# Channel mixing on stacked high and low halves of one batch, with the stacks built by DMAs inside SBUF

**Profile.** The page is one execution under the profiler, slowest core; times in us unless marked ns, Lnnn a source line. Parts: engine busy times, 40 slices in busy tenths (PEclk is TensorE's granted clock), DMA queues, the critical chain, the costliest instruction groups (busy, mean ns, idle before and its releaser), DMA issues.

```text
span 137.3 us, 2482 instructions; the slowest of 8 cores (136.5 to 137.3 us)
## 1 busy us (share of the span) xinstructions
PE 133.2 (97%) x983; PEld 77.5 (56%) x983; DVE 89.9 (66%) x180; ACT 50.5 (37%) x85; POOL 23.5 (17%) x40
## 2 busy tenths in 40 slices
PE   6999999999999999999999999999999999999993
PEld 1567945556484656746446457456554646464562
DVE  2454999964886998998898598646570545245031
ACT  3180979586207807030953920404030103001000
POOL 3269888000020001020202022000200000000000
PEclk9999999999999999999999999999999999999999
DMA  3999999999999999709830834714053300012022
GB/s 64 216 294 295 323 287 270 281 304 288 300 343 291 275 357 269 176 4 167 226 70 0 153 69 86 130 25 149 9 88 64 136 24 0 0 45 108 0 81 76
DMA packets 6843, 21.77 MB, mean 159 GB/s; under 512 B 880, under 2 KB 1264, under 8 KB 6832
## 3 DMA queue, kind: packets, MB, share of 16 engines
q1 hardware_dynamic: 5360, 17.17, 39.9%
q0 software_dynamic: 1296, 4.33, 17.1%
q10 hardware_dynamic: 176, 0.11, 0.3%
HBM read 19.51 MB, written 2.10 MB: 157 GB/s over the span
## 4 chain that ended last, share of the span: by engine, by line
PE 81%; DVE 13%; issue 3%; ACT 1%; DVEq 0%; ACTq 0%
PE acc L859 51%; PE gat L853 7%; PE acc L883 7%; PE mix L932 4%; PE mix L915 4%; DVE w L542 3%; PE mix L1003 2%; DVE xc L724 2%; PE acc L948 2%; PE gat L948 2%; DVE act L570 1%; DVE al L585 1%; DVE xp L552 1%; ACT ah L409 1%; DVE res L662 1%
## 5 line engine op out<-in xcount | busy, mean ns | idle before, releaser
L859 PE MATMUL acc<-w,ah 128*128 128x512 f16 (+2 forms) x272 | 68.2, 367 | 0.0
L859 PE MATMUL acc<-w,al 128*128 128x512 f16 (+2 forms) x136 | 40.1, 366 | 0.0
L859 PEld LDWEIGHTS acc<-w,ah 128*128 128x128 f16 x272 | 24.6, 98 | 21.7
L542 DVE SCALAR_TENSOR_TENSOR w<-stage,w 128x1160 f16<-128x1160 f32 (+1 forms) x16 | 21.3, 1365 | 1.4 <-ACT w L394 1.4
L409 ACT ACTIVATE ah<-act 128x512 f16<-128x512 f32 x16 | 9.6, 629 | 33.4 <-DVE act L576 20.0
L859 PEld LDWEIGHTS acc<-w,al 128*128 128x128 f16 x136 | 12.7, 98 | 12.7
L394 ACT ACTIVATE w<-stage 128x1160 f16<-128x1160 f32 (+1 forms) x16 | 17.9, 1160 | 0.1
L853 PE MATMUL gat<-w,ah 128*128 128x136 f16 (+1 forms) x128 | 16.2, 223 | 0.2 <-DVE w L542 0.2
L853 PEld LDWEIGHTS gat<-w,ah 128*128 128x128 f16 x128 | 10.9, 98 | 5.5 <-DVE w L542 0.7
L915 PEld LDWEIGHTS mix<-band,xp 128*128 128x128 f16 x192 | 12.3, 105 | 1.9 <-issue 1.1
L915 PE MATMUL mix<-band,xp 128*128 128x128 f16 x192 | 12.8, 231 | 0.2 <-DVE act L570 0.2
(11 more groups left out here) (120 smaller groups left out, 139.3 us busy)
## 6 DMA issues: line engine op xcount, KB each, us to landing
stage<-w_l_dram SPq DMA_DIRECT2D x8, 580.5 KB, 11.5
stage<-w_l_dram SPq DMA_DIRECT2D x8, 580.0 KB, 11.0
res<-b_l_dram POOLq DMA_DIRECT2D x8, 512.0 KB, 6.6
res<-x_dram SPq DMA_DIRECT2D x4, 512.0 KB, 16.2
out_dram<-res SPq DMA_DIRECT2D x7, 256.0 KB, 2.5
xc<-x_conv_dram SPq DMA_DIRECT2D x3, 516.0 KB, 7.4
stage<-lora_b_dram SPq DMA_DIRECT2D x2, 512.0 KB, 5.5
xc<-x_conv_dram SPq DMA_DIRECT2D x2, 258.0 KB, 5.0
```

Of the source, the lines that this page charges most:

```text
L542: return nc.vector.scalar_tensor_tensor(out=dst, in0=full, scalar=scale, in1=high, op0=ALU.mult, op1=ALU.subtract).then_inc(done, 1)
L859: nc.tensor.matmul(sums(n, c0, c1), operand(n, a, k), w[:, k, b, c0:c1], start=(k == 0 and i == 0), stop=False)
```

**Timings so far.**

- median of 3 runs: 139.92 us (139.91 to 140.29)
- the profiled execution: its time; span of its slowest core: 139.41 us; 137.3 us
- spans of the eight cores: 136.5 to 137.3 us
- granted TensorE clock: 1.0 on every core
- busy share of the span: TensorE, VectorE, ScalarE, GpSimd: 97%, 66%, 37%, 17%
- share of the chain that ended last: TensorE, VectorE, waiting for nothing shown, ScalarE: 81%, 13%, 3%, 1%
- median time from issue to landing of a bias DMA (512 KB counted): 6.6 us

**Computes.**

```python
# x: (64 batches, 64 channels, 1024); two layers, each adds its result to x
x = x + L0_ffn(grouped_conv9(x) + context)     # layer 0: Linear 1024->1024, top-2 LoRA experts
# layer 1: a kernel mixed per batch, then channel mixing, then Linear with LoRA experts
att   = softmax(mlp(cond))                              # (64, 8)
agg_w = einsum('bk,koi->boi', att, weight[..., 0])      # a 64x64 matrix per batch
agg_b = att @ bias_k
y     = einsum('boi,bih->boh', agg_w, x) + agg_b[:, :, None]   # channel mixing
x     = x + L1_ffn(y)
```

**Patch.** Each batch e of a tile gets a stack `x1s[:, t, e, :]` that has the high half of its 64 channels on one half of the partitions and the low half on the other. `aggh` and `aggl` hold, for each batch, the 64 x 64 matrix twice, once on either half of the partitions. One matmul against `aggh` then sums (high + low) x `aggh`, and one against `aggl` sums (high + low) x `aggl`; each has 64 moving columns and the batch's own 128 x 128 stack as weights. A fill is 8 x 2 x 2 = 32 matmuls of 64 columns in place of 24 of 128. ScalarE and VectorE still make `x1h` and `x1l` on whole tiles, now in one buffer each that is used again for each tile; the GpSimd queue issues four DMAs per tile into the stack, and four more, once, that copy `aggh` and `aggl` to the other half of the partitions. The two memsets of `aggh` and `aggl` are gone.

```diff
-        aggh = sb("aggh", [P, TILES, P], F16)
-        aggl = sb("aggl", [P, TILES, P], F16)
+        aggh = sb("aggh", [P, 2, TILES, CH], F16)
+        aggl = sb("aggl", [P, 2, TILES, CH], F16)
...
-        x1h = sb("x1h", [P, TILES, L], F16)
-        x1l = sb("x1l", [P, TILES, L], F16)
+        x1h = sb("x1h", [P, L], F16)
+        x1l = sb("x1l", [P, L], F16)
+        x1s = sb("x1s", [P, TILES, 2, L], F16)
...
+        def batch_rows(e):
+            return slice(e * CH, (e + 1) * CH)
...
         (GpSimd)
-            nc.gpsimd.memset(aggh[:, :, :], 0.0).then_inc(s_agg0, 1)
-            nc.gpsimd.memset(aggl[:, :, :], 0.0).then_inc(s_agg0, 1)
...
+            def stack_x1(t):
+                for part, there in enumerate((s_x1h, s_x1l)):
+                    pool.wait_ge(there, t + 1)
+                    for e in range(2):
+                        pool.dma_start(x1s[batch_rows((e + part) % 2), t, e, :], (x1h, x1l)[part][batch_rows(e), :])\
+                            .then_inc(s_x1s[t], 16)
+
+            def stack_mixed():
+                for tab, there in ((aggh, s_aggh), (aggl, s_aggl)):
+                    for e in range(2):
+                        pool.wait_ge(there, e + 1)
+                        pool.dma_start(tab[batch_rows(1 - e), e, :, :], tab[batch_rows(e), e, :, :])\
+                            .then_inc(s_aggs, 16)
+
             def bias1(t):
-                pool.wait_ge(s_x1h, t + 1)
-                pool.wait_ge(s_x1l, t + 1)
+                stack_x1(t)
                 pool.dma_start(res[:, t, :], b_l1.partition_broadcast(P), accum_op=ALU.add).then_inc(s_x1b[t], 16)
...
             for t in range(2, TILES):
                 bias1(t - 2)
+                if t == 2:
+                    stack_mixed()
                 bias0(t)
...
         (ScalarE, x1_high; VectorE, x1_low alike)
                 act.wait_ge(s_xb[t], 16)
-                nc.scalar.activation(x1h[:, t, :], res[:, t, :], ACT.Copy).then_inc(s_x1h, 1)
+                if t:
+                    act.wait_ge(s_x1s[t - 1], 16 * 4)
+                nc.scalar.activation(x1h[:, :], res[:, t, :], ACT.Copy).then_inc(s_x1h, 1)
...
         (TensorE, mix_channels)
-                pe.wait_ge(s_x1h, t + 1)
-                pe.wait_ge(s_x1l, t + 1)
+                pe.wait_ge(s_x1s[t], 16 * 4)
                 if t == 0:
                     pe.wait_ge(s_aggl, 2)
+                    pe.wait_ge(s_aggs, 16 * 4)
...
-                        for i, (a, b) in enumerate(SPLITS):
-                            m = nc.tensor.matmul(mix[:, j * P:(j + 1) * P], (x1h, x1l)[a][:, t, j * P:(j + 1) * P],
-                                                 (aggh, aggl)[b][:, t, :], start=(i == 0), stop=(i == 2))
+                        for e in range(2):
+                            c0 = j * P + e * CH
+                            for i, part in enumerate((aggh, aggl)):
+                                m = nc.tensor.matmul(mix[:, c0:c0 + CH], x1s[:, t, e, j * P:(j + 1) * P],
+                                                     part[:, e, t, :], start=(i == 0), stop=(i == 1))
```

More of the change, by code:

```diff
@@ L133, in adaln_ffn @@
         res = sb("res", [P, TILES, L])
-        x1h = sb("x1h", [P, TILES, L], F16)
-        x1l = sb("x1l", [P, TILES, L], F16)
-        warm = x1l[:, TILES - 1, 0:HALF]
+        x1h = sb("x1h", [P, L], F16)
+        x1l = sb("x1l", [P, L], F16)
+        x1s = sb("x1s", [P, TILES, 2, L], F16)
+        warm = x1l[:, 0:HALF]
         act32 = sb("act32", [P, 2, KT, P])
@@ L176, in adaln_ffn @@
         s_tie = sem("s_tie")
-        s_agg0 = sem("s_agg0")
+        s_aggs = sem("s_aggs")
         s_nthr = sem("s_nthr")
@@ L224, in adaln_ffn @@
         s_x1l = sem("s_x1l")
+        s_x1s = [sem(f"s_x1s{t}") for t in range(TILES)]
         s_x1b = [sem(f"s_x1b{t}") for t in range(TILES)]
@@ L461, in mixed_high @@
                 act.wait_ge(s_agg, 1)
-                act.wait_ge(s_agg0, 2)
                 for e in range(2):
-                    nc.scalar.activation(aggh[e * CH:(e + 1) * CH, :, e * CH:(e + 1) * CH],
-                                         agg[e * CH:(e + 1) * CH, :, :], ACT.Copy, scale=S_AGG)\
-                        .then_inc(s_aggh, 1)
+                    nc.scalar.activation(aggh[batch_rows(e), e, :, :], agg[batch_rows(e), :, :], ACT.Copy,
+                                         scale=S_AGG).then_inc(s_aggh, 1)
             def bias_high():
@@ L666, in x1_low @@
                 dve.wait_ge(s_x1h, t + 1)
-                nc.vector.tensor_tensor(x1l[:, t, :], res[:, t, :], x1h[:, t, :], ALU.subtract).then_inc(s_x1l, 1)
+                if t:
+                    dve.wait_ge(s_x1s[t - 1], 16 * 4)
+                nc.vector.tensor_tensor(x1l[:, :], res[:, t, :], x1h[:, :], ALU.subtract).then_inc(s_x1l, 1)
             def add_x1(n):
@@ L732, in mixed_low @@
                 for e in range(2):
-                    low(aggl[e * CH:(e + 1) * CH, :, e * CH:(e + 1) * CH], agg[e * CH:(e + 1) * CH, :, :],
-                        aggh[e * CH:(e + 1) * CH, :, e * CH:(e + 1) * CH], S_AGG, s_aggl)
+                    low(aggl[batch_rows(e), e, :, :], agg[batch_rows(e), :, :], aggh[batch_rows(e), e, :, :],
+                        S_AGG, s_aggl)
             def pair_high():
```

**After the run.** The kernel now needs 1.4% less time.

| | before | after |
|---|---|---|
| median | 140.05 us (4 runs, 139.91 to 140.29) | 138.09 us (4 runs, 138.01 to 138.23) |
| ratio after / before | | 0.9859, 95% interval 0.9841 to 0.9878 |
| profiled execution: time; span of the slowest core | 139.41; 137.3 us | 138.12; 136.3 us |
| from the start of the first layer-1 fill to the start of the last addition, the same on every core to 0.01 us | 62.29 us | 60.87 us |
| time minus span of the slowest core, mean | 2.17 us (17 later runs, 2.09 to 2.29) | 1.81 us (4 runs, 1.77 to 1.83) |

One execution of a later run, 160.87 us with two cores at a granted clock of 0.83, is left out of all figures.

The account below looks back on a forecast made before the run. TensorE was taken to bound the kernel, with the four layer-1 fills in the chain. The sum was 139.9 - 1.6 (fills) + 0.3 (expected wait) = 138.6 us, 8 times in 10 within 137.9 to 141.8 us.

Parts of the forecast that it names:

- A fill loses 0.41 us, 1.6 us over four: Layer-1 fills on TensorE: if columns set the spacing, it falls to about 29 ns and a fill to 0.93 us.
- loads would keep up: Weight loads in the layer-1 fills: some 20 ns of 98 ns go to columns, so loads fit under 29 ns spacing.
- All of a fill's gain reaches the end: Four layer-1 fills in the chain: what a fill gains or loses reaches the end in full, if inputs are there.
- 0.3 us of expected wait for the copies of `aggl`: Before the first fill at 72.7 us: last copy issued by about 69.5 us, 3 us to land; 0.3 us added.
- the reuse of `x1h` and `x1l`: Reused halves make ScalarE and VectorE wait for stacks; some microseconds of slack, priced at nothing.
- The layer-0 bias of tile 2: Bias transfer beside the chain: starts 5 us later than at 65.07 us, has slack, priced at nothing.
- The strongest way to the other side: Layer-1 fills: weight load sets 56 ns spacing, 1.79 us a fill, 0.45 us more, 141.7 us; chance of slower 0.34.

**Why the prediction was right, and where it was wrong.**

The forecast was 138.6 us, 1.3 us faster; measured were 138.09 us, 1.97 us faster. Direction, range and main cause were right; two smaller terms were wrong, and one was missing. The main cause of the outcome is that the fills' matmuls stand 29 ns apart instead of 56 ns: a fill is 32 x 29 = 0.93 us instead of 24 x 56 = 1.34 us. A kernel that is the old one but for matmuls of 64 columns, without stacks or new DMAs, shows the same stretch from the first fill to the last addition, 60.86 us against 60.87 us in the changed kernel and 62.29 us in the old one.

**A fill loses 0.41 us, 1.6 us over four.** Right to the hundredth: 0.93 us was forecast and measured. The 29 ns of the forecast is a little more than half of 56 ns, and it is what was measured. The argument was that a weight load spends only some 20 ns of its 98 ns on its 128 columns, worked out from two fp32 loads, so that loads would keep up; the trace after shows each matmul behind its own load at 29 ns. It does not show the 20 ns, nor how much shorter a matmul could be before the loads set the pace. The Trainium skill, "TensorE: Matmul & The Clock Gate", section "Back-to-back issue gap", gives N / 2.4 + 2.5 ns for the gap of an isolated matmul at the full clock, 55.8 ns for 128 columns and, as an estimate by its formula, 29.2 ns for 64; the trace has this spacing in a stream with loads, with 56 and 29 ns. The same section puts a sustained stream of loads and matmuls of 128 columns at about 81 ns each; here it measures 56 ns, and the measurement decides.

**All of a fill's gain reaches the end.** This step failed for the first fill. Of its 0.41 us, 0.22 us were lost: from the first fill to the last addition 1.42 us are gained, not 1.64. Counted from the start of the first fill, TensorE was free for the expert products behind it 0.41 us earlier, but `hwl`, the low half of an operand that they need, came only 0.2 us earlier, after 3.54 instead of 3.74 us. VectorE makes it after two pieces for the next step, `lift`, which reads what the fill wrote, and `input_low`, which makes its low halves; `lift` starts on the first half of the fill, and half a fill is 0.2 us shorter. TensorE stood for 0.06 us, and the products took 1.46 instead of 1.31 us. With `hwl` made between the two halves of `input_low` the stretch fell to 60.65 us, by all of the 0.22 us, and the stop was gone; the time, 137.96 us, is too near to 138.09 us to show it. Behind the other three fills the products found their inputs, and the full 0.41 us came through.

**0.3 us of expected wait for the copies of `aggl`.** The term was wrong: the copies landed in 2.1 us, not in times near the 6.6 us of a bias DMA before, and were there 2 us before the first fill. That it nearly equals the 0.22 us lost before the expert products is chance, and so is how near the forecast gain of 1.3 us comes to the 1.42 us inside the span. With the fills put back to 128 columns and all DMAs and waits kept, the stretch was 62.29 us, as before: the transfers and the reuse of `x1h` and `x1l` cost nothing; the reuse had been priced so. The layer-0 bias of tile 2, forecast to start 5 us later, started some 3.8 us later, counted against the first fill.

**What the sum left out: 0.36 us outside the span.** The forecast read the whole change from the span. But the time of an execution is longer than the span of its slowest core, by 2.17 us before and 1.81 us after. In the kernel before, an 8 KB block of instructions is fetched after the core's last work, at 138.8 us where the span ends at 137.3 us. The new DMAs make GpSimd's program longer, from 40 to 58 counted instructions, and no core fetches a block behind its work any more; one comes at about 80 us, while TensorE works. With nothing but 6 or 40 idle memsets behind GpSimd's last DMA the old kernel took 139.5 and 139.6 us instead of 140.0 us, with 1.83 and 1.82 us outside the span, and mean spans at most 0.14 us shorter. So the length of that program is enough to move both the fetch and the time. What waits for the block at the end is not shown. The two memsets that the change removes have no part in it: put back into the changed kernel, they left the ratio at 0.9859.

The parts, 1.42 and 0.36 us, make 1.78 of the 1.97 us. The interval of the ratio reaches from 1.7 to 2.2 us, and the start of the first fill differs by up to 1.3 us between the cores of a run. Against 17 later runs of the old kernel, with a median of 139.99 us, the gain is 1.90 us.

The strongest way to the other side, loads that hold the spacing at 56 ns and a time of 141.7 us, did not come about.

**What to carry to other kernels.**

Where matmuls of few columns follow each other, count columns and not instructions as long as a row or a short run shows that the weight loads keep up: halving the columns paid even with a third more matmuls and loads. When a stage on the path gets shorter, ask which of the next inputs hangs on its middle or on another engine, since it moves by less. Compare the time outside the span too: a change in the length of one engine's program can move the fetch of its last instructions, and here that went with 0.36 of the 1.97 us.

**What the runs showed of the hardware.**

- A 128 x 128 f16 weight load of 98 ns before every matmul leaves room for matmuls of 64 columns every 29 ns, at a granted clock of 1.0 (2.4 GHz) on all eight cores with TensorE 97% busy.
- DMAs inside SBUF issued by GpSimd take 0.52 to 0.62 us of that engine for 64 partitions, against 0.86 to 0.99 us for a bias DMA to 128 partitions; 32 KB land in 2.0 to 2.6 us, 128 KB in 2.2 to 5.1 us.
- A fetch of one 8 KB instruction block behind the work goes with about 0.36 us of time that no engine's row shows. The Trainium skill, "Runtime: NRT & Kernel Launch", section "Instruction fetch mechanics", says that a sequencer fetches the next block while it executes the current one, and that the cost is mostly hidden. The runs agree for a block fetched during the work: with it at about 100 us the mean slowest span was 137.70 and 137.72 us, against 137.84 us. For one at the end the time outside the span was 2.17 against 1.81 us.
